# Score maxima in pairs on row halves, token tiles that alternate, and shifts and row sums moved by transfers

### What is the reference?

```python
q = z @ wq @ fcq_w + fcq_b
k = z @ wk @ fck_w + fck_b
v = z @ wv @ fcv_w + fcv_b
scores = jnp.einsum('bihd,bjhd->bhij', q, k) / scale
attn = jax.nn.softmax(scores, axis=-1)
out = jnp.einsum('bhij,bjhd->bihd', attn, v)
return out.reshape(b, n, N_HEAD * D_V) @ fco_w + fco_b
```

### What was edited?

- K's high half also goes to the lower partitions of a second tensor (`K_below`, in the memory of `XTL`). In the slots "fourth product" and "remainders", which stand before and after the 32-column group, two units each run as matmuls with 64 rows, one on each half of the rows, with K's high half only. The slots "third product" and "fourth scores" are left empty.
- The units run three fewer ahead (`CATCH_UP` 1 for 4).
- Query tile u of a head takes every second token instead of 128 neighbours.
- The `nm` transposes and VectorE's copy after them are gone for blocks 1 to 7: four transfers write the shifts into `QL`. The `sums` transposes are gone for blocks 0 to 6: four transfers bring the row sums to `moved_sums`.
- The products `out` come before the fourth scores. VectorE copies the sums after the last maxima of the double cycle.

```diff
+SHIFT_MOVES = SUM_MOVES = 4 * 16
...
-CATCH_UP = 4
+CATCH_UP = 1
...
-    room = {"second scores": len(units) > 8, "fourth product": len(units) > 9, "remainders": 2}
+    room = {"second scores": len(units) > 8, "third product": len(units) > 9, "fourth scores": 0,
+            "fourth product": 2, "remainders": 2}
...
-    return (shifts_due(cycle) + maxima_behind(cycle, UNIT_SLOTS[0]) + sums_due(cycle)
-            + maxima_behind(cycle, *UNIT_SLOTS[1:8]) + products_due(cycle) + maxima_behind(cycle, UNIT_SLOTS[8]))
+    return (maxima_behind(cycle, *UNIT_SLOTS[0:6]) + products_due(cycle) + maxima_behind(cycle, *UNIT_SLOTS[6:]))
...
+        def every(tensor, start):
+
+            return tensor[:, start:start + OWN_TILES * (P - 1) + 1:OWN_TILES]
+
+        def first_of(q):
+            a, u = divmod(q, OWN_TILES)
+            return OWN * a + u
 
...
+
+                    sp.wait_ge(h_ready, NTB * HC)
+                    sp.dma_start(K_below[half(1), tokens(i)].bitcast(F32), KK[0:DK, tokens(i)].bitcast(F32)
+                                 ).then_inc(k_below_written, 16)
...
+            def move_shifts(g):
+
+                sp.wait_ge(shift_ready, g + 1)
+                for part in range(2):
+                    for a in range(2):
+                        sp.dma_start(QL[DK + part:DK + part + 1, queries_of(g, a)].bitcast(F32),
+                                     shift_parts[:, part, OWN_TILES * a:OWN_TILES * (a + 1)]
+                                     ).then_inc(shift_written, 16)
+
+            def move_sums(g):
+
+                sp.wait_ge(sums_copied, g + 1)
+                for part in range(2):
+                    row = DK + 32 * part
+                    for a in range(2):
+                        sp.dma_start(moved_sums[:, part, OWN_TILES * a:OWN_TILES * (a + 1)],
+                                     fo_u[row:row + 1, QB + OWN * a:QB + OWN * (a + 1)]).then_inc(sums_moved, 16)
+
             for g in range(1, BLOCKS):
-                sp.wait_ge(job_free, JOB_INDEX["nm", g] + 1)
-                sp.dma_start(QL[DK:DK + 2, QB * g:QB * (g + 1)].bitcast(F32), shift_rows[:, g % 2, :]
-                             ).then_inc(shift_written, 16)
+                move_shifts(g)
+                move_sums(g - 1)
 
...
-                if kind == "nm" and n >= 3:
-                    dve.wait_ge(shift_written, 16 * (n - 2))
-                dve.wait_ge(job_full, JOB_INDEX[kind, n] + 1)
                 if kind == "max":
+                    dve.wait_ge(job_full, JOB_INDEX[kind, n] + 1)
                     last = maximum(*n, full)
-                elif kind == "nm":
-                    last = nc.vector.tensor_copy(shift_rows[:, n % 2, :], full[0:2 * TPB, 0:P])
-                elif kind == "sums":
-                    last = row_sums(full)
                 elif kind == "out":
 
-                    dve.wait_ge(job_free, JOB_INDEX["sums", n] + 1)
+                    dve.wait_ge(sums_moved, SUM_MOVES * (n + 1))
+                    link(nc.vector.reduce_sum(qsum[:, :], moved_sums[:, :, :].rearrange("p r t -> p t r"), AXX))
+                    link(nc.vector.reciprocal(rsum[:, :], qsum[:, :]))
                     if n == 0:
                         dve.wait_ge(x_biased, OWN_TILES)
+                    dve.wait_ge(job_full, JOB_INDEX[kind, n] + 1)
                     last = add_products(full)
                 last.then_inc(job_free, 1)
 
...
 
             for cycle in DOUBLE_CYCLES:
-                for due in shifts_due(cycle):
-                    job(*due)
                 for _, unit in maxima_behind(cycle, UNIT_SLOTS[0]):
                     unit_job(unit)
-                for due in sums_due(cycle):
-                    job(*due)
-                for _, unit in maxima_behind(cycle, *UNIT_SLOTS[1:8]):
+                for _, unit in maxima_behind(cycle, *UNIT_SLOTS[1:6]):
                     unit_job(unit)
                 share(2 * cycle)
                 share(2 * cycle + 1)
@@ -964,12 +983,14 @@
                     share(2 * cycle + 3)
                 for due in products_due(cycle):
                     job(*due)
+                for _, unit in maxima_behind(cycle, *UNIT_SLOTS[6:8]):
+                    unit_job(unit)
                 if cycle < LAST_DOUBLE:
                     share(2 * cycle + 2)
+                for _, unit in maxima_behind(cycle, UNIT_SLOTS[8]):
+                    unit_job(unit)
                 if block_ends(cycle + 1):
                     copy_sums((cycle + 1) // CPB - 1)
-                for _, unit in maxima_behind(cycle, UNIT_SLOTS[8]):
-                    unit_job(unit)
                 if cycle < LAST_DOUBLE:
                     share(2 * cycle + 3)
             share(STEPS - 2)
...
-                row = QB * block_ + P * tile
-                return nc.tensor.matmul(full, QQ[:, row:row + P], KK[:, tokens(chunk)], start=True, stop=True)
+                return nc.tensor.matmul(full, every(QQ, QB * block_ + first_of(tile)), KK[:, tokens(chunk)], start=True, stop=True)
+
+            def half_tile(full, block_, unit, a):
+
+                if a == 1:
+                    pe.wait_ge(k_below_written, 16 * NTB)
+                chunk, tile = divmod(unit, TPB)
+                keys = (KK, K_below)[a]
+                return nc.tensor.matmul(full, every(QQ, QB * block_ + first_of(tile))[half(a), :], keys[half(a), tokens(chunk)], start=True,
+                                        stop=True)
 
...
+                found = maxima_behind(cycle, slot)
+                if len(found) < 2:
+                    for due in found:
+                        job(*due)
+                else:
+                    for rows, due in enumerate(found):
+                        job(*due, rows=rows)
 
...
                 find_maxima(cycle, "third product")
+                for due in products_due(cycle):
+                    job(*due)
                 scores(t + 3)
                 find_maxima(cycle, "fourth scores")
                 products_hi(s + 3)
                 find_maxima(cycle, "fourth product")
-                for due in products_due(cycle):
-                    job(*due)
                 for n in range(4):
                     products_lo_and_sums(s + n)
                 find_maxima(cycle, "remainders")
```

More of the change, by code:

```diff
@@ L182, in units_of_double @@
     return units_of(cycle) + units_of(cycle + 1)
[L185 to L194, removed]
 def products_due(cycle):
@@ L256, in build @@
         XTL = sb("XTL", [P, SEQ], F32R)
+        K_below = XTL
         X1T = sb("X1T", [P, SEQ])
@@ L325, in build @@
         shift_parts = sb("shift_parts", [P, 2, TPB])
-        shift_rows = sb("shift_rows", [2 * TPB, 2, P])
         Ph = sb("Ph", [P, RING, KPS * QB], F16)
@@ L333, in build @@
         rsum = sb("rsum", [P, TPB])
+        moved_sums = sb("moved_sums", [P, 2, TPB])
         banks = ctx.enter_context(nc.psum_tensor("banks", [P, 8, QB], F32))
@@ L371, in build @@
         shift_chain = sem("shift_chain")
-        k1_written = sem("k1_written")
+        k1_written, k_below_written = sem("k1_written"), sem("k_below_written")
+        sums_moved = sem("sums_moved")
         stored = sem("stored")
@@ L622, in around @@
                 elif what == "TQ":
-                    nc.scalar.copy(TQ[0:DK, :], take(act, what, i)[0:DK, 0:OWN]).then_inc(free_of(what, i), 1)
+                    nc.scalar.copy(TQ[0:DK, :].rearrange("k (p u) -> k u p", u=OWN_TILES), take(
+                        act, what, i)[0:DK, 0:OWN].rearrange("k (u p) -> k u p", u=OWN_TILES)).then_inc(free_of(what, i), 1)
                 elif what == "fkT":
@@ L781, in shift_stage @@
                 elif stage == 4:
+                    if g >= 2:
+                        dve.wait_ge(shift_written, SHIFT_MOVES * (g - 1))
                     done = nc.vector.tensor_reduce(shift_parts[:, 0, :].bitcast(F32R), shift[:, :, 0:1], AXX, ALU.max)
@@ L869, in around @@
                 elif what == "nm":
-                    nc.vector.tensor_copy(QL[DK:SCORE_ROWS, tokens(0)], take(dve, what, i)[0:2, :]
+                    nc.vector.tensor_copy(QL[DK:SCORE_ROWS, tokens(0)].rearrange(
+                        "r (a p u) -> r a u p", a=2, u=OWN_TILES), take(dve, what, i)[0:2, :].rearrange(
+                        "r (a u p) -> r a u p", a=2, u=OWN_TILES)
                                           ).then_inc(free_of(what, i), 1)
@@ L1132, in around @@
                     for u in range(OWN_TILES):
-                        last = nc.tensor.matmul(full[:, HEADS * u:HEADS * (u + 1)], TQ[:, P * u:P * (u + 1)],
+                        last = nc.tensor.matmul(full[:, HEADS * u:HEADS * (u + 1)], every(TQ, u),
                                                 key_bias[:, :, :].rearrange("p c a -> p (c a)"), start=True,
@@ L1189, in scores @@
                     else:
-                        pe.wait_ge(shift_written, 16 * g)
+                        pe.wait_ge(shift_written, SHIFT_MOVES * g)
                     if ("qp", g) in VECTOR_QUERIES:
```

(12 more changed lines are left out.)

### What does the profiler show before the change?

How to read it: one execution, slowest core, us unless ns; L and a number is a source line. 1 busy time by engine, 2 the same in 40 slices (tenths; PEclk the granted TensorE clock), 3 DMA queues, 4 the chain that set the end, 5 groups by cost and what they waited for, 6 DMA issues and landing times.

```text
span 241.8 us, 4389 instructions; the slowest of 8 cores (239.4 to 241.8 us)
## 1 busy us (share of the span) xinstructions
PE 231.6 (96%) x1573; PEld 153.5 (63%) x1573; DVE 158.7 (66%) x382; ACT 175.8 (73%) x252; POOL 163.3 (68%) x128
## 2 busy tenths in 40 slices
PE   7899999999889999999999999999999999999975
PEld 7879878677555556556665755666565565455474
DVE  1598867998776777557676755776576565353552
ACT  3388988877956779497687948759794886989411
POOL 6436843909797687697958859796795975867010
PEclk9999999999979999999999999999999999999999
DMA  5960001233100000000000000000000000000000
GB/s 124 262 126 4 1 3 43 54 79 67 24 0 0 1 3 0 1 3 1 0 3 0 0 5 0 0 3 1 0 3 1 0 3 0 1 5 0 0 3 23
DMA packets 6926, 5.11 MB, mean 21 GB/s; under 512 B 1127, under 2 KB 6456, under 8 KB 6904
## 3 DMA queue, kind: packets, MB, share of 16 engines
q1 hardware_dynamic: 5960, 4.24, 7.7%
q10 hardware_dynamic: 944, 0.59, 0.9%
HBM read 3.09 MB, written 0.13 MB: 13 GB/s over the span
## 4 chain that ended last, share of the span: by engine, by line
PE 86%; DVE 9%; issue 1%; ACT 1%; DMA 1%; POOLq 0%; POOL 0%; DVEq 0%; ACTq 0%
PE banks L1024 14%; PE banks L1248 12%; PE banks L1272 11%; PE banks L1200 11%; PE banks L1201 10%; PE banks L1016 5%; DVE pm L803 5%; PE banks L1282 4%; PE banks L1088 3%; PE banks L995 3%; PE banks L1232 3%; PE banks L1112 2%; PE banks L1124 2%; DVE Pl L926 1%; PE banks L1140 1%
## 5 line engine op out<-in xcount | busy, mean ns | idle before, releaser
L519 POOL TENSOR_TENSOR Pl<-work,Ph 128x1024 f16<-128x1024 f32 (+1 forms) x63 | 124.1, 1994 | 33.4 <-ACT work L685 33.3
L803 DVE TENSOR_REDUCE pm<-banks 128x1 f32<-128x512 f32 x128 | 85.7, 688 | 27.5 <-PE banks L1024 27.1
L675 ACT ACTIVATE Ph<-banks 128x1024 f16<-128x1024 f32 x64 | 65.7, 1027 | 33.5 <-PE banks L1201 33.4
L685 ACT ACTIVATE work<-banks 128x1024 f32<-128x1024 f32 x63 | 64.7, 1028 | 0.0
L1024 PE MATMUL banks<-KK,QQ 128*128 128x512 f32 x128 | 60.1, 495 | 2.0 <-DVE pm L803 1.4
L1200 PE MATMUL banks<-QQ,KK 128*128 128x512 f32 x128 | 52.1, 407 | 1.3 <-DMA QL<-shift_rows 0.5
L1201 PE MATMUL banks<-QL,K 66*128 66x512 f32 x128 | 50.6, 395 | 0.0
L1248 PE MATMUL banks<-Ph,TT 128*128 128x512 f16 x128 | 39.0, 392 | 0.0
L1024 PEld LDWEIGHTS banks<-KK,QQ 128*128 128x128 f32 x128 | 23.4, 192 | 21.0 <-DVE pm L803 7.7
L1272 PE MATMUL banks<-Pl,TT 128*32 128x512 f16 x256 | 31.0, 381 | 0.0
L1275 PE MATMUL banks<-Pl,ones 128*32 128x512 f16 x128 | 30.9, 381 | 0.0
(11 more groups left out here) (141 smaller groups left out, 292.5 us busy)
## 6 DMA issues: line engine op xcount, KB each, us to landing
X<-in_z SPq DMA_DIRECT2D x4, 256.0 KB, 7.4
QQ<-QQ SPq DMA_DIRECT2D x16, 64.0 KB, 2.0
fo_u<-in_fco_w SPq DMA_DIRECT2D x1, 512.0 KB
K<-KK SPq DMA_DIRECT2D x4, 128.0 KB, 2.2
fq<-in_fcq_w SPq DMA_DIRECT2D x1, 256.0 KB, 4.7
fk<-in_fck_w SPq DMA_DIRECT2D x1, 256.0 KB, 5.1
fv<-in_fcv_w SPq DMA_DIRECT2D x1, 256.0 KB, 5.6
w_int<-in_w_gate ACTq DMA_DIRECT2D x1, 192.0 KB, 4.8
```

The lines of the kernel that those rows point to most:

```text
L519: nc.gpsimd.tensor_tensor(Pl[:, t % RING, part], Pf[:, t % 2, part], Ph[:, t % RING, part], ALU.subtract).then_inc(lo_ready, 1)
L675: nc.scalar.activation(Ph[:, t % RING, :].rearrange("p (k q) -> p k q", k=KPS), scores, ACT.Exp)
L685: nc.scalar.activation(Pf[:, t % 2, :].rearrange("p (k q) -> p k q", k=KPS), scores, ACT.Exp).then_inc(exp_done, 1)
L803: return nc.vector.reduce_max(pm[:, block_ % 2, tile, chunk:chunk + 1], full, AXX)
```

### How fast was the old version?

| | |
|---|---|
| median of 3 runs | 243.63 us (241.78 to 243.66) |
| the profiled execution | 243.59 us, span of its slowest core 241.8 us |
| TensorE matmul busy | 231.6 us, 96% of the span; 20.89 us of the 21 us from 141 to 162 us |
| VectorE / ScalarE / GpSimd busy, 141 to 162 us | 13.96 / 15.70 / 17.02 us |
| share of TensorE in the chain that ended last | 86% |
| granted TensorE clock, 141 to 162 us | 1.00 |
| two double cycles (one block) in the middle | 140.98 to 150.88 and 150.88 to 161.84 us |
| `sums` transposes, the next matmul | start 153.82 us, the next at 154.21 us; the last scores before them start at 153.50 us |
| last matmuls before the group of 32 columns, its first | 148.73 us, 149.04 us |
| the last shift transfer, the scores that waited for it | issued at 204.6 us, started at 206.35 us |
| its last matmuls, the next of 128 columns | 150.57 us, 150.88 us |

### What was predicted before the run?

The prediction took TensorE to bound the kernel from about 80 to 204 us. Its sum: 243.6 - 9.7 (saved) + 12.7 (wait) + 0.4 (key transfers) = 247.0 us, range 239.5 to 251.5 us for 8 times in 10.

### Did it help?

Run time went up by 7.4%.

The changed kernel takes 261.47 us (259.75 to 261.84) against 243.64 us: the ratio is 1.0736, with a 95% interval of 1.0664 to 1.0808. It is slower by 17.8 us, and 10 us above the top of the forecast range.

The account below looks back on a forecast made before the run.

Parts of the forecast that it names:

- The direction: Whole kernel: slower by over 1%, chance 0.56; within 1% 0.22, faster by over 1% 0.22.
- the wait: TensorE at the next block's first scores, waiting for four shift transfers: about 2.1 us in six blocks, 12.7 us.
- a pair on row halves should cost one matmul: Maxima units on TensorE: 0.23 us per pair instead of two matmuls; 24 pairs save at most 5.6 us, taken as 4.
- 0.1 us per turn: TensorE at a change of row layout: a possible drain of about 0.1 us, as around the 32-column group.
- The transposes taken off: TensorE without seven `nm` and seven `sums` transposes: 2.6 us and 3.1 us saved.
- the 0.4 us put down for more key transfers: Before the loop: extra key transfers may cost 0.4 us.

### Why was the prediction wrong?

The main cause of the slowdown is that TensorE stands 2.2 us or more in each of six blocks at the first scores of the next block. The maxima units run three fewer ahead, so the shifts are ready only 2.36 us after the remainders pair (the last two maxima units of a double cycle) starts, and then go through four transfers issued one after the other. Standing there also puts TensorE's clock down to 1.2 GHz for most of the ten matmuls behind the stop, in 43 of 48 such stops on the 8 cores. With the lead alone put back the kernel took 237.25 us instead of 261.47 us, 6.3 us under the kernel before.

- **The direction and the wait were right, the wait a little small.** The prediction had the shifts ready 2.3 us after the pair, the last of four transfers landed at 6.0 us and TensorE there at 3.9 us. Measured in the chain of waits and the timeline: 2.36, 6.2 and 4.0 us. The sum had 2.1 us in each of six blocks and nothing in the seventh, 12.7 us. On the slowest core five of the stops cost 2.2 to 2.3 us, one 3.3 us, as its last transfer landed late, and the seventh 1.1 us: about 15.6 us. Between the run with the wait filled and the one with the lead put back lie 15.2 us. The Trainium skill, "DMA: Bandwidth & Descriptors", section "Anatomy of one DMA", gives a fixed cost of about 2.0 us for a transfer on GpSimd's path, whatever its size; the transfers here, issued by SyncE, come to the same, with 1.99 us for 1 KB.
- **The step that failed first: the sum had no term for the clock.** The prediction charged the wait for its own length alone. Behind four of the six long stops of the slowest core ten matmuls took 4.0 us, where they take 2.4 us at the full rate; in the block shown the granted clock was 0.57. Six times 1.6 us is 9.6 us, an estimate; filling the wait with eight unused matmuls kept the clock at 0.998 to 1.000 and gave back 9.0 us (252.47 us). The Trainium skill, "TensorE: Matmul & The Clock Gate", section "The HAM clock gate", has an idle array at half rate, 1.2 GHz; the trace agrees with that level, with 0.43 us from start to start against 0.23.
- **The second: "a pair on row halves should cost one matmul"; 24 pairs were put down as 4 us saved.** Undoing the pairs cost 0.66 us in the changed kernel and 0.68 us with the lead put back (237.93 against 237.25 us, where the ranges overlap), at most a fifth of that. The two halves run side by side, but TensorE loses about as much in turning to that layout and back. The prediction took 0.1 us per turn from the 32-column group; a pair lost nearly its whole 0.23 us. The Trainium skill, "TensorEngine Tiling (Array Packing)", section "Key Properties", says that a change of tiling mode drains TensorE; the trace agrees, with the next matmuls 0.44 and 0.33 us apart behind a pair, where 0.23 us is the rate.
- **The transposes taken off were sized well, in their sum.** 2.6 us for the shift transposes and 3.1 us for the ones of the row sums make 5.7 us. With the lead put back and the pairs undone, the kernel is 5.6 us under the one before (243.57 to 237.93 us). That also holds the other small edits, as the 0.4 us put down for more key transfers; no run takes off one kind of transpose alone. In the shift transposes most of the 0.38 us was a wait for a bank, but it went with them.
- **The sum, with the measured sizes:** 243.6 - 6.3 (transposes, pairs and key transfers) + 15.2 (wait) + 9.0 (clock) = 261.5 us. These sizes are differences between the runs, so they add up by themselves; what supports them is the trace, with 15.6 and 9.6 us for the wait and the clock. The forecast of 247.0 us had 9.7 us saved, 12.7 us of wait, 0.4 us for the key transfers and nothing for the clock; 3.4, 2.5 and 9.0 us are missing, less those 0.4.

Short lead and late transfers are only harmful together. With the short lead alone, and the shifts still turned on TensorE and moved in one transfer, the kernel took 246.87 us, 3.2 us above the one before; with the transfers and the old lead it is the fastest of all these kernels.

### What carries over to other kernels?

When a result moves from an engine to transfers, count its whole way from the last producer: ready time, issues that follow one another, landing; set it against the time at which the bounding engine arrives, and lengthen the lead in the same change. Charge a long stop of TensorE twice, for itself and for the slow matmuls behind it; here most stops of 2.2 us cost about 1.6 us more. Before counting on two matmuls on row halves to cost one, measure an isolated pair between matmuls of the full height: here it won almost nothing.

### What was not expected of the hardware?

- TensorE was nearly without a gap up to the wait and stood 2.2 us; of the ten matmuls behind it most ran at 1.2 GHz. The length of the stop alone does not settle it: of the 48 long stops of the profiled execution (2.04 to 3.48 us of idle time on 8 cores) 43 went with the lower clock, which came at the latest 1.8 us behind the stop, and five of 2.06 to 2.11 us were not. Stops of 0.83 us (short lead alone), of 0.95 us of idle time (the last waiting block) and of 1.35 us (one block with the wait filled) brought no fall of the clock. What decides it was not tried.
- Transfers of 1 KB in pieces of 8 bytes landed in 1.9 to 2.8 us, median 2.0 us, as fast as the 64 KB ones of the queries (2.0 us); their cost is the latency and the issues that follow one another (0.47 to 0.77 us each, median 0.59 us).
- Weights read at every second token cost nothing that shows: with the lead put back and the pairs undone, a single unit still takes 0.23 to 0.24 us of TensorE, and a weight load of them lasts 0.19 to 0.20 us as before.
